# Negative maxima written into the score banks by ScalarE, values made for two pairs, score and maximum units in alternation

**Profile.** How to read it: one execution, slowest core, us unless ns; L and a number is a source line. 1 busy time by engine, 2 the same in 40 slices (tenths; PEclk the granted TensorE clock), 3 DMA queues, 4 the chain that set the end, 5 groups by cost and what they waited for, 6 DMA issues and landing times.

```text
span 1169.8 us, 17793 instructions
## 1 busy us (share of the span) xinstructions
PE 1136.6 (97%) x7120; PEld 739.4 (63%) x7120; DVE 787.7 (67%) x1172; ACT 507.2 (43%) x648; POOL 585.6 (50%) x291
## 2 busy tenths in 40 slices
PE   6999999999999999999989999999999999999996
PEld 5565655555555555788876555555556565559985
DVE  4576665666666669875875665666666666787685
ACT  3134443444434344384243434444434444454543
POOL 2167575666767678001003767665757575721000
PEclk9899999999999999999989999999999999999999
DMA  6000000000000002201002000000000000120100
GB/s 167 15 1 15 1 15 1 15 15 1 14 1 15 1 1 73 82 1 50 1 1 86 14 2 15 1 15 1 14 1 14 1 1 1 37 73 10 37 1 36
DMA packets 29153, 24.62 MB, mean 21 GB/s; under 512 B 6160, under 2 KB 26512, under 8 KB 29072
## 3 DMA queue, kind: packets, MB, share of 16 engines
q1 hardware_dynamic: 29072, 23.49, 6.7%
HBM read 21.38 MB, written 2.10 MB: 20 GB/s over the span
## 4 chain that ended last, share of the span: by engine, by line
PE 91%; DVE 5%; ACT 2%; issue 1%; DMA 0%; SPq 0%; POOL 0%; ACTq 0%; DVEq 0%
PE ps L1301 22%; PE ps L1215 20%; PE ps L1187 15%; PE ps L1157 12%; PE ps L1227 9%; PE ps L1360 4%; PE ps L1203 2%; PE ps L1194 2%; PE ps L1167 1%; PE ps L1401 1%; ACT xT L955 1%; PE ps L1138 1%; DVE mpart L646 1%; DVE QV L867 1%; ACT xTh L952 0%
## 5 line engine op out<-in xcount | busy, mean ns | idle before, releaser
L501 POOL TENSOR_TENSOR acc<-acc,pb 128x1024 f32<-128x1024 f32 x180 | 445.5, 2475 | 165.3 <-ACT pb L1034 150.5
L646 DVE TENSOR_REDUCE mpart<-ps 128x1 f32<-128x512 f32 x512 | 318.7, 683 | 237.9 <-PE ps L1187 237.8
L1034 ACT ACTIVATE pb<-ps 128x1024 f32<-128x1024 f32 x256 | 262.1, 1027 | 419.1 <-PE ps L1301 419.1
L1215 PE MATMUL ps<-pb,vn 128*64 128x512 f32 x1024 | 247.5, 605 | 0.0
L1301 PE MATMUL ps<-pt 64*128 64x512 f32 x1536 | 235.1, 410 | 0.7 <-ACT qm L988 0.7
L1301 PEld LDWEIGHTS ps<-pt 64*128 64x128 f32 x1536 | 125.1, 184 | 135.0 <-issue 68.9
L1187 PE MATMUL ps<-pt 64*128 64x512 f32 x1536 | 202.7, 394 | 1.1 <-DVE gates L550 1.1
L1187 PEld LDWEIGHTS ps<-pt 64*128 64x128 f32 x1536 | 144.3, 186 | 37.4 <-issue 4.4
L501 POOL TENSOR_TENSOR acc<-pb 128x1024 f32<-128x1024 f32 x30 | 71.9, 2395 | 132.3 <-ACT pb L1034 132.3
L1215 PEld LDWEIGHTS ps<-pb,vn 128*64 128x64 f32 x1024 | 62.3, 136 | 111.0 <-issue 109.3
L455 POOL TENSOR_SCALAR veps<-mv 128x4 f32<-128x4 f32 x16 | 4.3, 268 | 221.9 <-DVE mv L587 221.7
(11 more groups left out here) (155 smaller groups left out, 1432.5 us busy)
## 6 DMA issues: line engine op xcount, KB each, us to landing
wraw<-in_L_cond_W_qkv_dram SPq DMA_DIRECT2D x32, 192.0 KB, 2.9
xs<-in_x_dram SPq DMA_DIRECT2D x4, 512.0 KB, 4.6
Wof<-in_L_cond_W_out_dram SPq DMA_DIRECT2D x2, 1024.0 KB, 5.2
W1s<-in_L_cond_W_dram SPq DMA_DIRECT2D x2, 1024.0 KB, 4.8
W2s<-in_L_cond_W_dram SPq DMA_DIRECT2D x2, 1024.0 KB, 7.1
out_dram<-xs SPq DMA_DIRECT2D x4, 512.0 KB, 2.6
Wm<-in_L_cond_W_mod_dram SPq DMA_DIRECT2D x2, 512.0 KB, 6.2
x_next<-in_x_dram SPq DMA_DIRECT2D x2, 512.0 KB, 6.8
```

Source lines behind the costliest of these rows:

```text
L501: g_.tensor_tensor(acc[:, c, :, :], other, pb[:, s % 4, :, :], ALU.add).then_inc(presum_done, 1)
L646: v.tensor_reduce(mpart[:, h * TPC + t, kc:kc + 1], ring[bank], AX.X, ALU.max).then_inc(ring_free[bank], 1)
L1034: a.activation(pb[:, s % 4, :, :], st[s % 2 if apart(p, s) else 0], ACT.Exp, scale=DH ** -0.5).then_inc(exp_done, 1)
L1215: i = mm(o_ps[hs, :], vn[par][:, t, hs], pb[:, s % 4, h, :], start=(t == 0), stop=(t == TT - 1))
```

**Starting point.**

| what | value |
|---|---|
| time, median of 3 runs | 1167.48 us (1166.76 to 1170.25) |
| the profiled execution: its time | 1171.54 us |
| the profiled execution: its span | 1169.8 us |
| TensorE (PE) busy | 1136.6 us, 97% |
| VectorE (DVE) busy | 787.7 us, 67% |
| GpSimd (POOL) busy | 585.6 us, 50% |
| ScalarE (ACT) busy | 507.2 us, 43% |
| granted TensorE clock, mean | 0.99 of full speed |
| chain that ended last | PE 91%, DVE 5%, ACT 2% |

**Computes.**

```python
qkv = x @ W_qkv
q, k, v = jnp.split(qkv, 3, axis=-1)
...
scale = DH ** (-0.5)
attn = jnp.einsum('bqhd,bkhd->bhqk', q, k) * scale
attn = jax.nn.softmax(attn, axis=-1)
out = jnp.einsum('bhqk,bkhd->bqhd', attn, v).reshape(Bq, Tq, INNER)
return out @ W_out + b_out
```

**Patch.**

- The row product (`negs` by `qm`) leaves the score step: six matmuls in place of eight. For every half, VectorE spreads the negated maxima over 128 columns for each of eight query tiles and heads, TensorE transposes the eight tiles straight into the score banks, and ScalarE copies them once to SBUF (`mb`). Ahead of every later score step of the half, ScalarE copies `mb` into that step's score banks, and the matmuls add onto it (`start=False`).
- The scores use both `st[0]` and `st[1]` in alternation; the maximum units have two banks in place of four, and one unit stands behind each score step.
- The values of two pairs are made at once, with rows of `x` as the stationary operand, so that they come with keys on partitions and need no transposes.
- The reciprocals of the row sums are taken in two halves from a copy that ScalarE makes.

Units and what stands beside a double step `d`:

```diff
+OWN_UNITS = [("max", 1, n) for n in range(3, 8)]
+NEXT_UNITS = [("max", 0, n) for n in range(8)] + [("max", 1, n) for n in range(3)]
...
+def unit(p, n):
+    if n < len(OWN_UNITS):
+        return p, OWN_UNITS[n]
+    return p + 1, NEXT_UNITS[n - len(OWN_UNITS)]
...
+def product_beside(p, d):
+    if p == PAIRS - 1:
+        return None
+    if d in (0, 1, 3, 4):
+        return p + 1, ("proj", {0: 0, 1: 1, 3: 3, 4: 2}[d])
+    if d in (6, 7) and p < PAIRS - 2:
+        return p + 2 - p % 2, ("v", 2 * (p % 2) + d - 6)
+    return None
+def sums_beside(p, d):
+    if d == 2 and p > 0:
+        return p - 1, 1
+    if d == 5:
+        return p, 0
+    return None
```

TensorE:

```diff
-                            for h in range(2):
-                                hs = slice(h * DH, (h + 1) * DH)
-                                i = mm(to[:, h, :], negs[hs, :] if k is None else k[hs, ks], q[hs, qs],
-                                       start=(k is not None and q is qh[par] and k is kh[par]), stop=k is None)
-                        i.then_inc(st_full, 1)
...
+            def negative_maxima(b, p, c, to, signal=True):
+                pe.wait_ge(mx_step, 2 * ((b * PAIRS + p) * 2 + c + 1))
+                for h in range(2):
                     for t in range(TPC):
-                        i = nc.tensor.transpose(small_ps[:, t * P:(t + 1) * P], ml[:, t, :].bitcast(F32), ident[:, :])
-                    i.then_inc(mT_full, 1)
-            def row_sums(b, p, c, used):
+                        i = mm(to[:, h, t * P:(t + 1) * P], mlb[:, h * TPC + t, :], ident[:, :], is_transpose=True,
+                               start=(t == 0), stop=(t == TPC - 1), skip_group_check=True)
+                if signal:
+                    i.then_inc(neg_full, 1)
...
+            def scores(b, p, par, s):
+                S = (b * PAIRS + p) * STEPS + s
+                c, t = divmod(s, TT)
+                ks, qs = slice(t * P, (t + 1) * P), slice(c * CH, (c + 1) * CH)
+                pe.wait_ge(fill_done, S + 1)
+                for k, q in ((kh[par], qh[par]), (kl[par], qh[par]), (kh[par], ql[par])):
+                    for h in range(2):
+                        hs = slice(h * DH, (h + 1) * DH)
+                        i = mm(st[s % 2][:, h, :], k[hs, ks], q[hs, qs], start=False, stop=q is ql[par], skip_group_check=True)
+                i.then_inc(st_full, 1)
...
+                    for t in range(2):
+                        ts = slice((2 * i + t) * P, (2 * i + t + 1) * P)
+                        n = 0
+                        for kin in range(KD):
+                            for w, xx in ((wvh, xnh), (wvh, xnl), (wvl, xnh)):
+                                last = mm(bank[:, t * 2 * P:(t + 1) * 2 * P], xx[:, kin, ts], w[:, kin, :], start=(n == 0), stop=(n == 5))
+                                n += 1
...
+                            negative_maxima(b, 0, 0, st[1], False)
+                        scores(b, p, par, 2 * d)
+                        max_unit(2 * d)
+                        wanted = product_beside(p, d)
+                        if wanted:
+                            projection(b, wanted[0], wanted[1], slot(None, b, p, wanted[1]))
+                        scores(b, p, par, 2 * d + 1)
+                        max_unit(2 * d + 1)
+                        if d == 3 or d == 7 and not last:
+                            pe.wait_ge(exp_done, (b * PAIRS + p) * STEPS + 2 * d + 1 + EXP_CREDIT)
+                            negative_maxima(b, p + (d == 7), 1 if d == 3 else 0, st[0])
+                        if d > 0:
+                            pv(b, p, 2 * d - 2)
+                            pv(b, p, 2 * d - 1)
+                        elif p > 0:
+                            pv(b, p - 1, STEPS - 2)
+                            pv(b, p - 1, STEPS - 1)
+                        wanted = sums_beside(p, d)
+                        if wanted:
+                            row_sums(b, *wanted)
```

ScalarE:

```diff
+            def take_negative_maxima(b, p, c):
+                g = b * PAIRS + p
+                act.wait_ge(neg_full, 2 * g + c + 1)
+                a.copy(mb[:, :, :], st[0]).then_inc(fill_done, 1)
+            def fill(S):
+                act.wait_ge(fill_done, S - S % TT + 1)
+                act.wait_ge(exp_done, S - 2 + 1 + EXP_CREDIT)
+                a.copy(st[S % 2], mb[:, :, :]).then_inc(fill_done, 1)
...
+                        S = g * STEPS + 2 * d + 2
+                        exponential(b, p, 2 * d)
+                        if d not in (3, 7):
+                            fill(S)
+                        if d == 1 and p > 0:
+                            take_output(b, p - 1, 1)
+                        if d == 5:
                             take_output(b, p, 0)
-                        a.activation(pb[:, s % 4, :, :], st[s % 2 if apart(p, s) else 0], ACT.Exp, scale=DH ** -0.5).then_inc(exp_done, 1)
-                        if s == (2 if last else 3) and p > 0:
-                            take_output(b, p - 1, 1)
-                        if s == 10 and not last:
-                            take_output(b, p, 0)
-                        for of_next, *item in side_items(p, s):
-                            side(b, p + 1 if of_next else p, 1 - par if of_next else par, item, r)
-                        if s == OT_STEP and p > 0:
+                        wanted = product_beside(p, d)
+                        if wanted:
+                            projection(b, wanted[0], 1 - par, wanted[1], slot(None, b, p, wanted[1]))
+                        exponential(b, p, 2 * d + 1)
+                        if d == 3:
+                            take_negative_maxima(b, p, 1)
+                        if d == 7 and not last:
+                            take_negative_maxima(b, p + 1, 0)
+                        if d < 7 or not last:
+                            fill(S + 1)
```

VectorE:

```diff
+                    cs = slice(part * CH // 2, (part + 1) * CH // 2)
+                    i = v.reciprocal(rec[:, cs], sums[:, cs])
...
-                        v.tensor_copy(ml[:, :, 0:P:DH], mx_v).then_inc(mx_step, 1)
-                        dve.wait_ge(mx_step, 3 * n + 2)
-                        v.tensor_tensor(ml[:, :, 1:P:DH], mx_v, ml[:, :, 0:P:DH].bitcast(F32),
-                                        ALU.subtract).then_inc(mx_step, 1)
...
+                    dve.wait_ge(mx_step, 2 * m + 1)
+                    if m > 0:
+                        dve.wait_ge(neg_full, m)
+                    v.tensor_scalar(mlb[:, :, :], mx[:, :].unsqueeze(2).to_broadcast([P, 2 * TPC, P]), -1.0, None,
+                                    ALU.mult).then_inc(mx_step, 1)
...
+                    for d in range(STEP2):
+                        max_unit(2 * d)
+                        if d == 0 and p > 0:
+                            normalise(b, p - 1, 0)
+                        if d == 5 and p > 0 and not last:
+                            normalise(b, p - 1, 1)
+                        wanted = product_beside(p, d)
+                        if wanted:
+                            projection(b, wanted[0], 1 - par, wanted[1], slot(None, b, p, wanted[1]))
+                        max_unit(2 * d + 1)
+                        if d == 3 and p > 0:
+                            if last:
+                                over_sums(b, p - 1, 1)
+                                normalise(b, p - 1, 1)
+                            else:
+                                over_sums(b, p - 1, 1, 0)
+                        if d == 4 and p > 0 and not last:
+                            over_sums(b, p - 1, 1, 1)
+                        if d == 6 and not last:
+                            over_sums(b, p, 0, 0)
+                        if d == 6 and last:
+                            over_sums(b, p, 0)
+                            normalise(b, p, 0)
+                        if d == 7 and not last:
+                            over_sums(b, p, 0, 1)
```

More of the change, by code:

```diff
@@ L46 @@
 Y_CREDIT = 4
[L49 to L52, removed]
-RING_MAIN = (PAIRS - 1) * RING_PAIR + RING_LAST
[L54 to L63, removed]
+STEP2 = STEPS // 2
+RING_FIRST = {0: 7, 1: 7, 2: 8, 3: 8}
+RING_NEXT = 15
+RING_PAIR = 16
+RING_LAST = 5
+RING_MAIN = (PAIRS - 1) * RING_PAIR + RING_LAST
+BIAS_STEP = 4
+GATE_STEP = 2
+WO_SPLIT = 3
+WOL_STEP = 4
+STAT_STEPS = (1, 3)
+LEAD_STEP = 6
+REST_STEP = 7
 VECTOR_ADDS = 9
-STAT_STEPS = (3, 6)
 NORM_STEP = 8
-WOL_STEP = 8
-SPLIT_STEP = 11
+SPLIT_V_STEP = 4
+SPLIT_STEP = 13
 LN3_BEFORE = 3
@@ L112, in side_items @@
[L112 to L125, removed]
+OWN_UNITS = [("max", 1, n) for n in range(3, 8)]
+NEXT_UNITS = [("max", 0, n) for n in range(8)] + [("max", 1, n) for n in range(3)]
+LEADING = [("proj", 0), ("proj", 1), ("v", 0), ("v", 1), ("proj", 3), ("proj", 2), ("v", 2), ("v", 3)]
@@ new lines, in sums_beside @@
+def sums_beside(p, d):
[4 more added lines that the diff above has]
+    return None
+BANK5, BANK5_FULL = {}, {}
+for p_ in range(PAIRS):
+    for d_ in range(STEP2):
+        if product_beside(p_, d_):
```

(145 more changed lines are left out.)

383 lines of the change are left out of this document (138 added, 245 removed).

**Outcome.** Slower: a run takes 5.7% more time than it did.

The changed kernel takes 1236.34 us (1232.68 to 1236.83, four runs) against 1168.87 us for the kernel before, run beside it: a ratio of 1.0572, 95% interval 1.0543 to 1.0601. It is slower by 67 us, where 28 us less were forecast.

What follows compares the result with a forecast made beforehand. The prediction took TensorE alone to bound attention: 1167.5 us before, less 56 us of net work saved, plus 29 us of waits for ring banks, gave 1140 us, between 1114 and 1157, with 0.87 for faster.

Steps and rivals of the forecast that it cites:

- the ring: Attention blocks without a projection: TensorE waits for VectorE to free both maximum banks, 36 times some 0.8 us, 29 us added.
- the fills: Score steps: ScalarE's copies of the maxima, some 5 us per two steps lasting over 6, expected to be ready.
- what leaves TensorE's list leaves the time, as long as no other engine becomes late: Attention: TensorE alone is the bound, busy all 50.00 us from 300 to 350 us, so work removed there shortens the kernel.
- what the row product costs: Score steps: two of eight matmuls, 0.24 us in each of 256 steps, 61 us saved.
- Net: 61 + 16 - 21 = 56 us: TensorE's work in attention: row product 61 us and values' transposes 16 us leave, added transposes 21 us come; 56 us saved.
- the transposes: Maxima's transposes on TensorE: 0.147 us each, 272 in place of 128, 21 us added.
- put at no change: The values' products on TensorE keep their number of columns, 12 matmuls in 2.98 us before, so no change in time.
- 0.15 us of handover: Maximum units: estimate added to VectorE's two reductions of 0.683 us, making 1.5 us until both banks are free.
- a loop through ScalarE: Score steps: exponential, fill and scores loop through one engine; fills 0.2 us late add 51 us, 1191 us; slower overall 0.09.

**Why the prediction was wrong.**

**The main cause of the outcome.** The new order of the work made TensorE stand still for 70 us that it did not stand still before: 38.7 us for VectorE to free the two PSUM banks of the maximum units (the ring), 26.2 us for ScalarE's copy out of the bank in which the products with the values add up (the output bank), 5.2 us for ScalarE's copies of the maxima into the score banks (the fills); the clock behind these waits cost about 15 us more, by estimate. Against that stood a saving of some 23 us of TensorE's work, less than half of what was forecast, because the same order makes unlike products take turns. That it is the order is shown by runs that moved little else: with a second output buffer the changed kernel (1236 us) took 1203.91 us, and with a later place for one unit in two blocks (a block is two score steps with what stands beside them) and an earlier one for one copy as well, 1180.97 us; while the old kernel with its own products put into such turns took 1239.37 us in place of 1171.68. That the change can pay in a better order is not shown: no variant of the changed kernel was faster than the kernel before.

**The step that failed.** The prediction held that "what leaves TensorE's list leaves the time, as long as no other engine becomes late". What leaves was priced by durations read in the old order, 56 us where 23 were measured; and of the hand-offs by which another engine can become late it looked at two and not at the output bank, whose 26.2 us of waits it had at nothing, like the some 15 us that the clock cost.

**Right: what bounds the kernel and what the row product costs.** The prediction held that TensorE's list sets the time in attention, that the row product is 0.24 us of each score step, and that the score matmuls go on as before. With the row product alone left out, the old kernel's middle pair took 51.54 us in place of 55.25, 3.71 us against 3.8; the kernel as a whole took 50 us less, for TensorE's busy time fell by 57.5 us and 5 us of new idle time came up, most of it at the last pair of each batch.

**Wrong: "Net: 61 + 16 - 21 = 56 us" of work saved.** Measured, about 23. Per middle pair the score steps gave 3.9 us (sixteen of 1.03 us became fourteen of 0.80 and two of 0.69), and the transposes came out cheaper than taken (1.02 us for eight, not 1.18). But durations were carried over from a row in which they stood among their like. Fourteen units of a pair that now stand before another kind of product take 0.79 us, not 0.69: 1.4 us. Six projections and products of values, put at no change, rose from 1.49 to 1.58 us and to 1.63 us: 0.7 us. That is 2.1 us lost of the 3.5 us per pair that the forecast had; with what the transposes and scores gave beyond it, the starts add up to a gain of 2.0 us per pair. That turns alone add such work was shown in the old kernel: put into turns, its same 7120 matmuls kept TensorE busy 37.6 us longer, of which an estimated 8 us are new starts behind 48 new waits. The Trainium skill, "TensorEngine Tiling (Array Packing)", section Tiling Modes, says that a change of the tiling mode, not only of the tile, drains TensorE. The trace agrees: units and scores use 64 rows, projections 128 rows by 128 columns, products with the values 128 by 64, and a run of matmuls that ends at such a border is some 0.1 us longer. Where the mode stays it is not: row sums are 128 by 64 as well, and eight products with the values take 1.76 us before them (304.71 to 306.47 us of the kernel after) against 1.86 us before scores (344.33 to 346.19 us).

**Right in mechanism, a little small: the ring.** 29 us were forecast, 36 waits of 0.8 us in the blocks without a projection; it was 38.7 us in 42 waits, most of 0.77 to 0.79 us, where they were expected. The estimated 0.15 us of handover is in the trace too: the reductions of one block end at 324.68 us and the unit starts at 324.83. The rest is mostly longer ones around the first pair of each batch (the longest of 2.8 us, behind VectorE's work on the bias) and at the last. Starting anew costs a little more: a unit begins 0.95 us late where the profile's idle time says 0.78.

**Missed: the output bank.** The prediction looked at two hand-offs, ring banks and fills, and wrote "as long as no other engine becomes late" for the rest. The half before must be multiplied on VectorE, then the output copied on ScalarE, before TensorE may write the output bank again. The diff put all three into block 5, the multiply behind that block's first unit; before, the multiply stood in step 9 and the copy in step 10, and TensorE never waited for the copy. In twelve pairs it now waited 1.75 us, in the last pair of each batch 2.64 us. Most of it is one instruction: in these twelve pairs the multiply takes 2.12 us and lies beside an addition of GpSimd (in one of them the addition runs from 323.81 to 326.17 us, the multiply from 324.59 to 326.71); the eighteen multiplies of the changed kernel beside which GpSimd rests take 0.68 or 0.69 us, and all 32 of the kernel before some 0.69. That VectorE's multiply would have done no harm at its old length was not tried. The second buffer took this wait from 26.2 to 4.3 us, and 32 us off the time.

**Missed: the clock.** Mean granted clock fell from 0.99 to 0.978. In block 5 of one pair TensorE rested 0.78 us and soon after 1.75 us, and from about 327.5 us it ran at half its rate (0.50, the level of 1.2 GHz, where 1.00 is 2.4), so that one product took 3.48 us in place of 1.94. Five of the twelve pairs with these two rests had this, and such a pair takes 58.77 us in place of 57.21; the other seven kept the full clock behind the same rests, and what decides is not shown. With the second buffer the mean clock is 0.984.

**Right: the fills.** They were expected to be ready, and TensorE waited 5.2 us for them, in the last pairs alone. The strongest way to be slower that was named, a loop through ScalarE, was not what happened: with fills of one column, ScalarE lost 186 us of work and the kernel 5.6 us.

**The sum by pair.** 55.25 us before, less 2.0 of work, plus two ring waits of 0.95, one output wait of 1.92 (325.62 to 327.54 us) and half of the clock's 1.56 give 57.9 us; measured are 57.99 us as the mean of two pairs of the first batch. Five such pairs of a batch make 13 to 14 of the 30 us by which each attention stage became longer (the first product with the output weights came 30.6 us later in the first batch, and 29.3 us more in the second). The first pair and the last two give the rest: more waits of the same kinds stand there, but they were not taken apart one by one. There must also lie what makes the best of the variants, whose middle pairs take 54.2 us, a microsecond less than before, still 9 us slower as a whole.

**What to carry to other kernels.**

When TensorE is full, the cost of a product is read with its neighbours: price it by starts in the order that it will have, and count how often products of different row or column size meet. When a change redraws the order of the work, follow every buffer that is written again around its whole loop (who frees it, in which place of that engine's list, behind what), not only those that the change names; a wait that vanishes may only have hidden the next, so look at the waits of each variant and not at its time alone. Two short rests close together may cost more than their length, where the clock falls behind them as it did here in five of twelve pairs.

**What the runs showed of the hardware that was not expected.**

- ScalarE's copy of a 128x1024 tile of 32-bit numbers from SBUF into two score banks takes 1.017 us, as long as the exponential of that size (1.025 us).
- VectorE's multiply of two 128x512 operands in SBUF took from 0.68 to 2.12 us in the changed kernel, and the spreading of the maxima over 128x1024 from 0.69 to 2.54 us. The twelve longest multiplies all lie beside an addition on GpSimd, the eighteen of 0.68 or 0.69 us beside none; and the two shortest of the 32 spreadings, 0.69 and 0.70 us, are the two beside which GpSimd rests. The Trainium skill, "GPSIMD Engine Reference", section Specifications, says that GpSimd shares its SBUF interfaces with VectorE and that instructions with two SBUF inputs contend; the trace agrees, with 2.12 us beside the addition and 0.68 to 0.69 us without one. The spreading has one SBUF input, and was slowed too.
- TensorE fell to half its clock after rests of 0.78 and 1.75 us in one block, in five of the twelve pairs that had such rests; it did not do so in the middle pairs of the kernel before, where it never rested.
